# Order of the first group's inputs and products, masks on GpSimd, factor products one group later

## The chip, the cores and the metric

The kernel runs on one core of a Trainium2 chip: TensorE (PE) multiplies matrices into PSUM, VectorE (DVE), ScalarE (ACT) and GpSimd (POOL) work on tiles of 128 partitions, and SyncE (SP) issues most transfers. The engines run side by side and wait for each other only on semaphores. The metric is the device time of one execution in microseconds. Times of the profile count from the start of its span.

## What is computed

`x` is (128, 32, 512) in float32. Two layers are added to it in turn:

```python
# layer 0: b is the batch (4 x 256 rows in its own test, 128 x 32 here)
base  = einsum('bsi,oi->bso', x, W)                    # 512 x 512
low   = einsum('bsi,bir->bsr', x, lora_A[label[b]])    # rank 32, one of 5 matrices A
x     = x + base + einsum('bsr,or->bso', low, lora_B_w) * 0.5
# layer 1, for each of the 32 heads h: a causal convolution along 512 places
K     = 2 * Re( sum_n Ct[h, n] * exp(dtA[h, n] * l) )  # l = 0..511, 64 values of n
y     = irfft(rfft(x) * rfft(K)) + x * D[h]
x     = x + y * (place < length[b])
```

Products go in two parts: an operand is split into a high part in a rounded type and a low part (the operand less its high part), and three products hi x hi, lo x hi, hi x lo replace one in full precision.

## The kernel before

The 32 heads are handled in `G` = 8 groups of 4; a group's `x` is 4 chunks (`CH`) of 128 rows by 512 columns (4 heads x 128 tokens).

**First part, a group at a time.** `low_products` (L527 to L529) makes 4 x 3 products of `x` with the differences of A's matrices to the first. VectorE selects the row's label out of them (`select_low`, L699, L702), ScalarE and VectorE split the result into `low_stack` (L447, L448, L712). `y_products` (L535 to L537) makes 4 output blocks m, each of 4 x 3 products with W, into the banks `y_ps`; `times_b` (L542) adds the selected low part times B to a block. In groups 1 to 7 blocks 0 and 1 come first, and then `times_b` for both. ScalarE takes blocks 0 and 2 out of PSUM (`take_y`, L452), VectorE blocks 1 and 3 (L717). ScalarE makes the high part of the next group's `x` (L440), VectorE the low part (L676).

**Group 0 and W.** The first matrix of A is folded into W: four products of `a0` with `b_raw` (L559, `fold_ps`, one to a chunk of W, held in `low_ps[1]`, two banks of `k_bank` and `y_ps[3]`). GpSimd adds the unit matrix to a chunk's diagonal block (L286), VectorE adds half the fold product (`add_w`, L684), ScalarE makes the high part (L433), VectorE the low part (L690). The chunks come in `FOLD_ORDER` = 0, 3, 1, 2, so that the bank `y_ps[3]` becomes free first. TensorE does the folds, then all low products of group 0, then the W products chunk by chunk. VectorE makes the label masks (L741 to L747) between chunk 3 and `select_low(0)`. SP queues x's and W's chunks and the indices, ScalarE the transfers of A, `a0` and `b_raw` (L419 to L421).

**The convolution's kernel.** GpSimd works out its parameters (from L287 on), ScalarE applies tanh, exp and sin in group `FUNCS_G` = 3 (L501 to L505), GpSimd makes the factors, with VectorE's reciprocal in between (L779). Ahead of group `KPROD_G` = 5 TensorE multiplies the factors (L587, L590) into `k_bank`. ScalarE copies them to `k_sb` (L508) after `take_y` of block 0 of that group, SP stores them (L239) and reads them back as Toeplitz tiles `t_raw` (L245).

**Second part, a head at a time.** ScalarE makes the high part of a tile and a copy of its first block (L458, L460) and the high part of a head of x1 (L470), GpSimd the tile's low part (L410), VectorE that of x1 (L721); TensorE multiplies (L626 to L630); VectorE blends the result in by the length mask (L790); SP stores it. For the first heads this begins in group 7: ScalarE's queue there is tile and x1 of head 0, of head 1, then `stack_highs(7)`, `take_y` of block 0, heads 2 and 3, `take_y` of block 2. VectorE's is x1 of heads 0 and 1, `select_low(7)`, `split_stack(7)`.

Of the kernel before, what the change touches and what calls it, by code (L numbers as in the profile page):

```python
# [13 lines left out]
P = 128  # L14
H = 32
L = 512
CH = L // P
# [19 lines left out]
KPROD_G = 5  # L37
FOLD_ORDER = (0, 3, 1, 2)
# [6 lines left out]
def conditioned_residual(nc, xt, idx, w_t, a_t, a0_t, b_t, log_dt, ssm, d_skip, out):  # L45
    ctx = ExitStack()
    with ctx:
# [73 lines left out]

        x_load = [sem(f"x_load{g}") for g in range(G)]
        x_first = [sem(f"x_first{c}") for c in range(CH)]
        w_load = [sem(f"w_load{c}") for c in range(CH)]
        a_load = sem("a_load")
# [25 lines left out]
        x_lo_done = sem("x_lo_done")
        x_used = sem("x_used")
# [113 lines left out]
        def _(pool):  # L266
# [16 lines left out]
            for c in FOLD_ORDER:  # L283
# [131 lines left out]
        def _(act):  # L415
            s = nc.scalar

            def load_const():
                act.dma_start(a_raw[:], a_t).then_inc(a_load, 16)  # L419
                act.dma_start(a0[:], a0_t).then_inc(fold_load, 16)  # L420
                act.dma_start(b_raw[:], b_t).then_inc(fold_load, 16)  # L421

            def split_a_hi(c0, c1, n):
                act.wait_ge(a_diffed, n)
                s.copy(a_s[:, 0, c0:c1, :], a_diff[:, c0:c1, :]).then_inc(a_hi_done, 1)
# [5 lines left out]
            def split_w_hi(i):  # L431
                act.wait_ge(w_added, i + 1)
                s.copy(w_s[:, 0, FOLD_ORDER[i], :], w_raw[:, FOLD_ORDER[i], :]).then_inc(w_hi_done, 1)  # L433

# [55 lines left out]
            for g in range(1, G):  # L490
# [29 lines left out]
        def _(pe):  # L520
# [34 lines left out]

            pe.wait_ge(fold_load, 32)
# [5 lines left out]
            for c in range(CH):  # L562
                pe.wait_ge(x_hi_done, c + 1)
                pe.wait_ge(x_lo_done, c + 1)
                pe.wait_ge(a_lo_done, 1 if c == 0 else 2)
                last = low_products(0, c, c == 0, c == CH - 1)
            last.then_inc(low_done, 1)
            for i, c in enumerate(FOLD_ORDER):
                pe.wait_ge(w_lo_done, i + 1)
                for m in range(CH):  # L570
                    if i == 0 and m == 3:
                        pe.wait_ge(w_added, 2)
                    last = y_products(0, m, c, i == 0)
                    if i == CH - 1 and m == CH - 1:
                        last.then_inc(x_used, 1)
                    if i == CH - 1 and m > 0:
# [5 lines left out]
            for g in range(1, G):  # L582
# [11 lines left out]
                pe.wait_ge(x_lo_done, splits(g))  # L594
# [58 lines left out]
        def _(dve):  # L653
# [8 lines left out]
            def diff_a(c0, c1):  # L662
                n = c1 - c0
                v.tensor_tensor(a_diff[:, c0:c1, :].rearrange("p c (l r) -> p c l r", r=RANK),
                                a_raw[:, c0:c1, 1:NLAB, :],
                                a_raw[:, c0:c1, 0:1, :].to_broadcast([P, n, NLAB - 1, RANK]),
                                ALU.subtract).then_inc(a_diffed, 1)

            def split_a_lo(c0, c1, n):
                dve.wait_ge(a_hi_done, n)  # L670
                v.tensor_tensor(a_s[:, 1, c0:c1, :], a_diff[:, c0:c1, :], f32(a_s[:, 0, c0:c1, :]),
                                ALU.subtract).then_inc(a_lo_done, 1)

# [5 lines left out]
            def add_w(i):  # L679
                c = FOLD_ORDER[i]  # L680
                if i == 0:
                    dve.wait_ge(folded, 1)
                dve.wait_ge(w_plus, i + 1)
                v.scalar_tensor_tensor(w_raw[:, c, :], fold_ps[c], LORA_SCALING, w_raw[:, c, :],  # L684
                                       ALU.mult, ALU.add).then_inc(w_added, 1)

            def split_w_lo(i):
                c = FOLD_ORDER[i]
                dve.wait_ge(w_hi_done, i + 1)
                v.tensor_tensor(w_s[:, 1, c, :], w_raw[:, c, :], f32(w_s[:, 0, c, :]), ALU.subtract)\  # L690
                    .then_inc(w_lo_done, 1)
# [141 lines left out]
```

## Time and profile before

| | us |
|---|---|
| median of 3 runs (208.46 to 210.41) | 208.63 |
| the profiled execution | 208.16 |
| its span, first to last instruction | 206.3 |
| mean granted TensorE clock | 0.957 |

The profiled execution is 0.47 us below the median, and 1.86 us of it lie around the span. Engines wait for semaphores, and a row of the timeline ends with the idle time ahead of it and with what ended that. Clock 1.00 is 2.4 GHz, 0.50 is 1.2 GHz.

### The profile page before, as it was taken

To read this page: it belongs to the slowest core of one execution; us is meant where nothing else is said; L and a number is where in the kernel's file an instruction comes from. 1 tells how busy PE (TensorE), PEld (TensorE's weight loads), DVE (VectorE), ACT (ScalarE), POOL (GpSimd) and SP (SyncE) were. 2 spreads that over 40 slices of the span, in tenths; PEclk is the share of its full clock that TensorE was granted. 3 is DMA by queue.
4 is the path that set the end of the run, shared out by engine and by line. 5 is a ranking of instruction groups with operands and counts; after the bars stand their busy time and mean duration, and the time that the engine had idled before them with its cause. 6 is when DMAs were issued, how large, how long until landed. Compare 5 with 4: busy or idle time off the path is not lost.

```text
span 206.3 us, 2642 instructions
## 1 busy us (share of the span) xinstructions
PE 190.9 (93%) x902; PEld 157.6 (76%) x902; DVE 131.2 (64%) x166; ACT 88.8 (43%) x159; POOL 95.5 (46%) x125
## 2 busy tenths in 40 slices
PE   6496799999999999927999999999999999999994
PEld 2184688888788888814688888888899999999994
DVE  0689688539537248150055373476399999999983
ACT  2620752340343942230004522527277777777720
POOL 1166889999000074892000000505177777777730
PEclk9799699999999999995599999999999999999999
DMA  6899891000000000000000191100079888978734
GB/s 198 306 387 370 326 380 40 0 0 0 5 0 0 0 0 0 3 2 0 0 0 2 40 308 73 51 0 0 3 209 305 267 304 288 306 283 264 273 149 158
DMA packets 13262, 27.33 MB, mean 132 GB/s; under 512 B 2466, under 2 KB 3010, under 8 KB 12354
## 3 DMA queue, kind: packets, MB, share of 16 engines
q1 hardware_dynamic: 12818, 26.52, 37.4%
q10 hardware_dynamic: 432, 0.66, 0.9%
q8 instruction: 7, 0.11, 0.2%
q14 instruction: 5, 0.04, 0.1%
HBM read 18.69 MB, written 8.47 MB: 132 GB/s over the span
## 4 chain that ended last, share of the span: by engine, by line
PE 81%; DVE 8%; POOL 5%; DMA 3%; ACT 1%; issue 1%; ACTq 0%; POOLq 0%
PE y_ps L535 12%; PE y_ps L536 12%; PE y_ps L537 12%; PE y_ps L628 8%; PE y_ps L629 8%; PE y_ps L630 8%; POOL phase L304 4%; PE low_ps L527 3%; PE y_ps L626 3%; PE low_ps L528 3%; PE y_ps L542 3%; PE low_ps L529 3%; DMA b_raw<-in_b_t 3%; PE k_bank L587 2%; DVE low_sel L702 2%; DVE xs L676 1%
## 5 line engine op out<-in xcount | busy, mean ns | idle before, releaser
L410 POOL TENSOR_TENSOR t_s<-t_raw,t_s 128x512 fp32r<-128x512 f32 x32 | 41.8, 1306 | 62.8 <-ACT t_s L458 62.8
L535 PE MATMUL y_ps<-xs,w_s 128*128 128x512 f32 x128 | 50.6, 395 | 3.1 <-DVE w_s L690 3.1
L537 PE MATMUL y_ps<-xs,w_s 128*128 128x512 f32 x128 | 50.5, 394 | 0.0
L536 PE MATMUL y_ps<-xs,w_s 128*128 128x512 f32 x128 | 50.4, 394 | 0.0
L721 DVE TENSOR_TENSOR xs<-x_all,xs 128x512 fp32r<-128x512 f32 x32 | 37.3, 1164 | 2.1 <-ACT xs L470 2.0
L628 PE MATMUL y_ps<-xs,t_s 128*128 128x256 f32 (+2 forms) x96 | 34.9, 363 | 0.0
L717 DVE COPY x_all<-y_ps 128x512 f32<-128x512 f32 x16 | 11.1, 691 | 35.3 <-PE y_ps L542 35.2
L629 PE MATMUL y_ps<-xs,t_s 128*128 128x256 f32 (+2 forms) x96 | 32.3, 336 | 0.0
L630 PE MATMUL y_ps<-xs,t_s 128*128 128x256 f32 (+2 forms) x96 | 32.1, 335 | 0.0
L535 PEld LDWEIGHTS y_ps<-xs,w_s 128*128 128x128 f32 x128 | 24.4, 191 | 8.8 <-DVE w_s L690 3.5
L536 PEld LDWEIGHTS y_ps<-xs,w_s 128*128 128x128 f32 x128 | 24.4, 191 | 5.3
L537 PEld LDWEIGHTS y_ps<-xs,w_s 128*128 128x128 f32 x128 | 24.3, 190 | 5.3
L458 ACT CAST t_s<-t_raw 128x512 fp32r<-128x512 f32 x32 | 20.0, 624 | 16.5 <-PE y_ps L626 16.5
L790 DVE COPY_PREDICATED x_all<-len_mask,y_ps 128x512 f32<-128x512 int32 (+1 forms) x32 | 23.5, 735 | 3.1 <-PE y_ps L626 3.1
L676 DVE TENSOR_TENSOR xs<-x_all,xs 128x1024 fp32r<-128x1024 f32 (+1 forms) x18 | 22.9, 1284 | 2.3 <-ACT xs L440 2.0
L447 ACT CAST low_stack<-low_sel 32x512 fp32r<-32x512 f32 x8 | 5.0, 619 | 42.1 <-DVE low_sel L702 42.1
L470 ACT CAST xs<-x_all 128x512 fp32r<-128x512 f32 x32 | 19.7, 617 | 1.5 <-PE y_ps L537 1.5
L628 PEld LDWEIGHTS y_ps<-xs,t_s 128*128 128x128 f32 x96 | 18.1, 189 | 1.5
L629 PEld LDWEIGHTS y_ps<-xs,t_s 128*128 128x128 f32 x96 | 18.2, 189 | 1.4
L630 PEld LDWEIGHTS y_ps<-xs,t_s 128*128 128x128 f32 x96 | 18.0, 188 | 1.3
L452 ACT COPY x_all<-y_ps 128x512 f32<-128x512 f32 x16 | 9.4, 585 | 22.1 <-PE y_ps L542 22.1
L440 ACT CAST xs<-x_all 128x1024 fp32r<-128x1024 f32 x14 | 14.0, 1048 | 10.4 <-PE y_ps L537 10.4
(121 smaller groups left out, 247.8 us busy)
## 6 DMA issues: line engine op xcount, KB each, us to landing
t_raw<-k_pad SPq DMA_DIRECT2D x32, 256.0 KB, 4.7
out<-x_all SPq DMA_DIRECT2D x31, 256.0 KB, 3.6
x_all<-in_xt SPq DMA_DIRECT2D x7, 1024.0 KB, 6.7
x_all<-in_xt SPq DMA_DIRECT2D x4, 256.0 KB, 5.5
w_raw<-in_w_t SPq DMA_DIRECT2D x4, 256.0 KB, 7.5
a_raw<-in_a_t ACTq DMA_DIRECT2D x1, 320.0 KB, 4.6
b_raw<-in_b_t ACTq DMA_DIRECT2D x1, 256.0 KB, 6.1
out<-x_all SPq DMA_DIRECT2D x2, 128.0 KB, 1.7
```

What stands on the lines that cost most here:

```text
L410: g.tensor_tensor(t_s[:, 1, k % TS, :], t_raw[:, k % TR, ::-1], f32(t_s[:, 0, k % TS, :]), ALU.subtract).then_inc(t_lo_done, 1)
L458: s.copy(t_s[:, 0, k % TS, :], t_raw[:, k % TR, ::-1]).then_inc(t_hi_done, 1)
L470: s.copy(xs[:, 0, h % XS, :], x1_head(h)).then_inc(x1_hi_done, 1)
L535: mm(o, w_s[:, 0, c, w], hi, start=first, stop=False)
L536: mm(o, w_s[:, 1, c, w], hi, start=False, stop=False)
L537: return mm(o, w_s[:, 0, c, w], lo, start=False, stop=False)
L628: mm(y, t_hi, hi, start=lag == 0, stop=False)
L629: mm(y, t_lo, hi, start=False, stop=False)
L630: last = mm(y, t_hi, lo, start=False, stop=lag == last_chunk)
L676: v.tensor_tensor(xs_part(1, g, c0, c1), x_part(g, c0, c1), f32(xs_part(0, g, c0, c1)), ALU.subtract).then_inc(x_lo_done, 1)
L721: v.tensor_tensor(xs[:, 1, h % XS, :], x1_head(h), f32(xs[:, 0, h % XS, :]), ALU.subtract).then_inc(x1_lo_done, 1)
L790: v.copy_predicated(x1_head(h)[:, c0 * P:c1 * P], len_mask[:, c0:c1, :] .rearrange("p c b -> p (c b)"), o).then_inc(blended, 1)
```

## The change

- **Transfers.** All inputs come from SP's queue, in this order: x chunk 0, A's chunk 0, `a0`, `b_raw`, W0, x chunk 1, A's other chunks, x chunks 2 and 3, W1, the indices, W2, W3, then group 1 and the rest as before. ScalarE issues none.
- **W.** The order is 0, 1, 2, 3. Chunk 0 goes in two pieces of 256 columns. ScalarE copies the fourth fold product out of `y_ps[3]` into `k_sb`, which is not yet in use.
- **TensorE in group 0.** Low products of chunk 0, the folds, W products of chunk 0, low products of chunks 1 to 3, W products of chunks 1 to 3.
- **GpSimd** takes over from VectorE the difference of A's chunks 1 to 3 and its low part, the low part of x chunk 3 of group 0, and the label masks. They stand among its additions to W's diagonal: W0, A, x, W1, masks, W2, W3.
- **VectorE** does `select_low(0)` after W2 instead of before it.
- **The convolution's kernel.** `KPROD_G` is 6. `RECIP_G` = 4 keeps the reciprocal in its group. Sin comes ahead of `take_y` of block 0 in group 3.

```diff
-KPROD_G = 5
-FOLD_ORDER = (0, 3, 1, 2)
+KPROD_G = 6
+RECIP_G = 4
+PIECES = ((0, 0, 256), (0, 256, 512), (1, 0, 512), (2, 0, 512), (3, 0, 512))
...
             load_first(0)
+            sp.dma_start(a_raw[:, 0, :, :], a_t[:, 0, :, :]).then_inc(a_load[0], 16)
+            sp.dma_start(a0[:], a0_t).then_inc(fold_load, 16)
+            sp.dma_start(b_raw[:], b_t).then_inc(fold_load, 16)
+            load_w(0)
             load_first(1)
-            load_w(FOLD_ORDER[0])
+            sp.dma_start(a_raw[:, 1:CH, :, :], a_t[:, 1:CH, :, :]).then_inc(a_load[1], 16)
             load_first(2)
             load_first(3)
+            load_w(1)
...
-            for c in FOLD_ORDER[1:]:
-                load_w(c)
+            load_w(2)
+            load_w(3)
...
+            plus_one(0)
+            rest = slice(1, CH)
+            pool.wait_ge(a_load[1], 16)
+            g.tensor_tensor(a_diff[:, rest, :].rearrange("p c (l r) -> p c l r", r=RANK),
+                            a_raw[:, rest, 1:NLAB, :],
+                            a_raw[:, rest, 0:1, :].to_broadcast([P, CH - 1, NLAB - 1, RANK]),
+                            ALU.subtract).then_inc(a_diffed_rest, 1)
+            pool.wait_ge(a_hi_done, 2)
+            g.tensor_tensor(a_s[:, 1, rest, :], a_diff[:, rest, :], f32(a_s[:, 0, rest, :]),
+                            ALU.subtract).then_inc(a_lo_rest, 1)
+            pool.wait_ge(x_hi_done, CH)
+            g.tensor_tensor(xs_part(1, 0, CH - 1, CH), x_part(0, CH - 1, CH),
+                            f32(xs_part(0, 0, CH - 1, CH)), ALU.subtract).then_inc(x_lo_last, 1)
+            plus_one(1)
+            pool.wait_ge(idx_load, 16)
+            lab_f = idx_f[:, 0, :]
+            step(g.tensor_copy(idx_f[:], idx_i[:]))
+            step(g.tensor_scalar(lab_neg[:], lab_f, 0.0, float(NLAB), ALU.is_lt, ALU.mult))
+            step(g.tensor_tensor(lab_f, lab_f, lab_neg[:], ALU.add))
+            step(g.tensor_scalar(lab_f, lab_f, 0.0, float(NLAB - 1), ALU.max, ALU.min))
+            g.tensor_scalar(lab_first[:], lab_f, 1.0, 1.0, ALU.is_equal, ALU.mult).then_inc(lab_masks, 1)
+            for l in range(2, NLAB):
+                g.tensor_scalar(lab_mask[:, l, :], lab_f, float(l), 1.0, ALU.is_equal, ALU.mult)\
+                    .then_inc(lab_masks, 1)
+            plus_one(2)
+            plus_one(3)
...
-            load_const()
             split_first_hi(0)
-            split_a_hi(0, 1, 1)
+            split_a_hi(0, 1, a_diffed)
+            split_w_hi(0)
+            split_w_hi(1)
+            act.wait_ge(folded, 1)
+            s.copy(fold_kept_sb, fold_ps[3]).then_inc(fold_kept, 1)
             split_first_hi(1)
-            split_a_hi(1, CH, 2)
+            split_a_hi(1, CH, a_diffed_rest)
             split_first_hi(2)
             split_first_hi(3)
-            split_w_hi(0)
-            split_w_hi(1)
             split_w_hi(2)
             split_w_hi(3)
+            split_w_hi(4)
             stack_highs(0)
...
+            low_products(0, 0, True, False)
+
             pe.wait_ge(fold_load, 32)
             for c in range(CH):
                 rows = slice(c * RANK, (c + 1) * RANK)
                 last = mm(fold_ps[c], a0[rows, :], b_raw[rows, :], start=True, stop=True)
             last.then_inc(folded, 1)
+            for m in range(CH):
+                pe.wait_ge(w_lo_done, 1 + m // 2)
+                if m == CH - 1:
+                    pe.wait_ge(fold_kept, 1)
+                y_products(0, m, 0, True)
+            pe.wait_ge(a_lo_rest, 1)
+            for c in range(1, CH):
...
+                last = low_products(0, c, False, c == CH - 1)
             last.then_inc(low_done, 1)
-            for i, c in enumerate(FOLD_ORDER):
-                pe.wait_ge(w_lo_done, i + 1)
+            for c in range(1, CH):
+                pe.wait_ge(w_lo_done, 2 + c)
...
+            add_w(0)
+            add_w(1)
+            split_w_lo(0)
+            split_w_lo(1)
             split_x_lo(0, 1, 2, 2)
-            split_a_lo(1, CH, 2)
-            add_w(0)
             split_x_lo(0, 2, 3, 3)
...
             add_w(2)
             split_w_lo(2)
             add_w(3)
             split_w_lo(3)
+            dve.wait_ge(lab_masks, NLAB - 1)
+            select_low(0)
+            add_w(4)
+            split_w_lo(4)
             split_stack(0)
```

## Rows read from the trace of the kernel before

**Rows 1.** The page, part 1: busy us, share of the span, instructions.

```profile
PE 190.9 (93%) x902; PEld 157.6 (76%) x902; DVE 131.2 (64%) x166; ACT 88.8 (43%) x159; POOL 95.5 (46%) x125
```

**Rows 2.** Timeline of PE, group 0: start, us, engine, line, idle before.

```profile
7.78 1.22 PE L559 MATMUL low_ps<-b_raw,a 32*128 32x512 f32 x1 [3.20 <-DMA b_raw<-in_b_t]
...
8.79 1.06 PE L559 MATMUL low_ps<-b_raw,a 32*128 32x512 f32 x1
...
21.91 0.79 PE L535 MATMUL y_ps<-xs,w_s 128*128 128x512 f32 x1 [3.06 <-DVE w_s L690]
...
29.78 0.39 PE L527 MATMUL low_ps<-xs,a_s 128*128 128x512 f32 x1
```

**Rows 3.** Timeline of PE, end of group 4 to the Toeplitz part.

```profile
88.32 0.39 PE L542 MATMUL y_ps<-low_stack,b_stack 96*128 96x512 f32 x1
93.99 1.22 PE L587 MATMUL k_bank<-phase 128*128 128x256 f32 x2 [5.28 <-POOLq L404]
...
100.68 0.80 PE L527 MATMUL low_ps<-xs,a_s 128*128 128x512 f32 x1
...
116.60 0.40 PE L527 MATMUL low_ps<-xs,a_s 128*128 128x512 f32 x1
...
131.22 0.40 PE L527 MATMUL low_ps<-xs,a_s 128*128 128x512 f32 x1
...
139.40 0.63 PE L542 MATMUL y_ps<-low_stack,b_stack 96*128 96x512 f32 x2
...
145.84 0.39 PE L628 MATMUL y_ps<-xs,t_s 128*128 128x512 f32 x1
```

**Rows 4.** Stretches: us; busy PE, PEld, DVE, ACT, POOL; clock; DMA share, GB/s.

```profile
21.90:24.60 2.70, 2.69 (x6) 2.15 (x7) 1.94 (x3) 2.07 (x4) 2.27 (x6) 0.50 0.99 401
...
94.00:100.60 6.60, 6.60 (x16) 3.92 (x16) 0.00 (x0) 0.00 (x0) 0.00 (x0) 0.50 0.00 0
100.70:103.10 2.40, 2.40 (x7) 1.92 (x7) 0.00 (x0) 0.00 (x0) 0.00 (x0) 0.50 0.00 0
...
9.00:13.50 4.50, 4.50 (x20) 3.06 (x15) 3.57 (x5) 1.24 (x2) 2.11 (x5) 0.77 1.01 403
```

**Rows 5.** Timeline of ACT, groups 5 to 7.

```profile
111.07 1.02 ACT L508 COPY k_sb<-k_bank 128x1024 f32<-128x1024 f32 x1
...
125.21 0.59 ACT L452 COPY x_all<-y_ps 128x512 f32<-128x512 f32 x1 [1.37 <-PE y_ps L542]
...
128.93 0.62 ACT L458 CAST t_s<-t_raw 128x512 fp32r<-128x512 f32 x1
```

**Rows 6.** Timeline of SP's queue, and the tile `t_raw` from 110 to 152 us.

```profile
116.83 14.46 SPq L245 DMA_DIRECT2D t_raw<-k_pad  x9
...
DMA to landing us min/median/max: 3.0/4.8/5.7
```

**Rows 7.** Timeline of DVE, group 0's end and group 7.

```profile
25.89 2.51 DVE L676 TENSOR_TENSOR xs<-x_all,xs 128x1024 fp32r<-128x1024 f32 x2 [0.25 <-ACT xs L440]
...
133.16 1.23 DVE L721 TENSOR_TENSOR xs<-x_all,xs 128x512 fp32r<-128x512 f32 x1 [0.46 <-ACT xs L470]
134.32 0.67 DVE L699 TENSOR_TENSOR low_sel<-low_ps,lab_first 32x512 f32<-32x512 f32 x1
...
138.02 0.68 DVE L712 TENSOR_TENSOR low_stack<-low_sel,low_stack 32x512 fp32r<-32x512 f32 x1 [0.69 <-ACT low_stack L447]
```

**Rows 8.** Groups of ACT and POOL (mean ns), then single lines (min/median/max ns).

```profile
L433 ACT CAST w_s<-w_raw 128x512 fp32r<-128x512 f32 x4 | 2.5, 620 | 11.0 <-DVE w_raw L684 11.0
...
L410 POOL TENSOR_TENSOR t_s<-t_raw,t_s 128x512 fp32r<-128x512 f32 x32 | 41.8, 1306 | 62.8 <-ACT t_s L458 62.8
...
L286 POOL TENSOR_TENSOR w_raw<-w_raw,ident x4: 462/695/865, 7.4 to 12.4; 128x128 f32<-128x128 f32 x4
...
L304 POOL TENSOR_TENSOR e_p<-e_p,e_r x6: 319/325/841, 19.7 to 24.7; 128x64 f32<-128x64 f32 x6
```

**Rows 9.** Waits: who for whom, us in total, times, longest.

```profile
POOL tmp L304 <- ACT phase L505: 20.8, 1, 20.8
```

More of the change, by code:

```diff
@@ L124, in conditioned_residual @@
         w_load = [sem(f"w_load{c}") for c in range(CH)]
-        a_load = sem("a_load")
+        a_load = [sem(f"a_load{i}") for i in range(2)]
         fold_load = sem("fold_load")
@@ L148, in conditioned_residual @@
         dve_own = sem("dve_own")
-        masks = sem("masks")
+        lab_masks = sem("lab_masks")
+        len_masks = sem("len_masks")
         x_hi_done = sem("x_hi_done")
         x_lo_done = sem("x_lo_done")
+        x_lo_last = sem("x_lo_last")
         x_used = sem("x_used")
@@ L282, in _, with plus_one @@
             pool.wait_ge(ident_done, 1)
-            for c in FOLD_ORDER:
+            def plus_one(c):
                 d = slice(c * P, c * P + P)
@@ L416, in _, with split_a_hi @@
             s = nc.scalar
[L418 to L424, printed above, removed]
+            def split_a_hi(c0, c1, diffed):
+                act.wait_ge(diffed, 1)
                 s.copy(a_s[:, 0, c0:c1, :], a_diff[:, c0:c1, :]).then_inc(a_hi_done, 1)
@@ L431, in split_w_hi @@
             def split_w_hi(i):
+                c, first, last = PIECES[i]
                 act.wait_ge(w_added, i + 1)
-                s.copy(w_s[:, 0, FOLD_ORDER[i], :], w_raw[:, FOLD_ORDER[i], :]).then_inc(w_hi_done, 1)
+                s.copy(w_s[:, 0, c, first:last], w_raw[:, c, first:last]).then_inc(w_hi_done, 1)
             def split_x_hi(g, half):
@@ L560, in _ @@
             last.then_inc(folded, 1)
-            for c in range(CH):
-                pe.wait_ge(x_hi_done, c + 1)
-                pe.wait_ge(x_lo_done, c + 1)
-                pe.wait_ge(a_lo_done, 1 if c == 0 else 2)
-                last = low_products(0, c, c == 0, c == CH - 1)
+            for m in range(CH):
[5 more added lines that the diff above has]
+            for c in range(1, CH):
+                pe.wait_ge(x_hi_done, c + 1)
+                if c < CH - 1:
+                    pe.wait_ge(x_lo_done, c + 1)
+                else:
+                    pe.wait_ge(x_lo_last, 1)
+                last = low_products(0, c, False, c == CH - 1)
             last.then_inc(low_done, 1)
-            for i, c in enumerate(FOLD_ORDER):
-                pe.wait_ge(w_lo_done, i + 1)
+            for c in range(1, CH):
+                pe.wait_ge(w_lo_done, 2 + c)
                 for m in range(CH):
[L571 to L574, printed above, removed]
+                    last = y_products(0, m, c, False)
+                    if c == CH - 1 and m == CH - 1:
                         last.then_inc(x_used, 1)
-                    if i == CH - 1 and m > 0:
+                    if c == CH - 1 and m > 0:
                         if m == 1:
@@ L679, in add_w @@
             def add_w(i):
[L680 to L685, printed above, removed]
+                c, first, last = PIECES[i]
+                fold = fold_ps[c] if c < CH - 1 else fold_kept_sb
+                dve.wait_ge(folded if c < CH - 1 else fold_kept, 1)
+                dve.wait_ge(w_plus, c + 1)
+                v.scalar_tensor_tensor(w_raw[:, c, first:last], fold[:, first:last], LORA_SCALING,
+                                       w_raw[:, c, first:last], ALU.mult, ALU.add).then_inc(w_added, 1)
             def split_w_lo(i):
-                c = FOLD_ORDER[i]
+                c, first, last = PIECES[i]
                 dve.wait_ge(w_hi_done, i + 1)
-                v.tensor_tensor(w_s[:, 1, c, :], w_raw[:, c, :], f32(w_s[:, 0, c, :]), ALU.subtract)\
-                    .then_inc(w_lo_done, 1)
+                v.tensor_tensor(w_s[:, 1, c, first:last], w_raw[:, c, first:last],
+                                f32(w_s[:, 0, c, first:last]), ALU.subtract).then_inc(w_lo_done, 1)
             def select_low(g):
@@ L762, in _ @@
             for c in range(CH):
-                v.tensor_scalar(len_mask[:, c, :], len_f, place[:, c:c + 1], None, ALU.is_gt)\
-                    .then_inc(masks, 1)
+                v.tensor_scalar(len_mask[:, c, :], idx_f[:, 1, :], place[:, c:c + 1], None, ALU.is_gt)\
+                    .then_inc(len_masks, 1)
             take_y(0, 1)
@@ L776, in _ @@
                     split_x_lo(g + 1, 2, 4, splits(g + 1))
-                if g == KPROD_G - 1:
+                if g == RECIP_G:
                     dve.wait_ge(k_den, 1)
@@ L784, in _ @@
                 take_y(g, 3)
-            dve.wait_ge(masks, NLAB - 1 + CH)
+            dve.wait_ge(len_masks, CH)
             def blend(h, o, c0, c1, n):
```

49 lines of the change are left out of this document (18 added, 31 removed).

## The prediction

> **What bounds the kernel now.** Read the page's table of engines first: TensorE is busy 190.9 of 206.3 us [rows 1], so a gain must come from the places where it waits, or runs below full clock. The timeline of PE shows three waits. At the start it waits for `b_raw` (3.20 us) and, with all of group 0's low products and half of its W products done, for the third W piece (3.06 us, at 21.91); group 1 starts at 29.78 [rows 2]. The third wait is 5.28 us, at 93.99: the kernel's factor products ahead of group 5 wait for GpSimd's factors [rows 3]. The view by stretches adds the granted clock: a mean of 0.77 from 9.0 to 13.5, after the first wait, 0.50 (1.2 GHz) from 21.9 to 24.6, after the second, and 0.50 from 94.0 to 103.1, after the third, though the engine was busy throughout [rows 4]. From 116.60 to 145.84 the timeline shows no idle time of PE: group 6 takes 131.22 - 116.60 = 14.62 us, group 7 ends and the Toeplitz part runs from 145.84 to the end, 60.5 us [rows 3]. The change leaves that part's work alone, so I sum what happens before it.
>
> **Factor products moved from group 5 to group 6.** Group 4's last product starts at 88.32, and group 5's low products could start at about 88.55 (such products follow each other at 0.23 us, the rest of their 0.39 overlaps) [rows 3].
> - The wait goes, 93.99 - 88.55 = 5.4 us: the factors, ready at 93.99, are now asked for after group 5, at 88.55 + 14.62 = 103.2 [rows 3], with 9.2 us to spare. Sin, moved ahead of one copy of ScalarE, works inside that slack, and so I cost it at nothing; without the slack it would be worth that copy, 0.59 us [rows 5].
> - The products take 100.68 - 93.99 = 6.69 us at half clock [rows 3]. After unbroken work they should meet full clock: at least half, 3.35 us, at most 6.69 again. I take 3.5, near the lower end, as the products beside them halve (0.43 to 0.23 us). Gain 3.2.
> - Group 5's first low products run 2.4 us at 0.50 [rows 4]; at full clock that is 1.2 us less. Gain 1.2.
> Together 9.8 us: group 6's low products begin near 106.7 (call it U) instead of 116.60.
>
> **What is late next: the Toeplitz tiles.** Behind the products stands a chain which had slack and is now a group closer to its reader. ScalarE copies `k_sb` after `take_y` of m = 0 of the same group. In group 6 that `take_y` starts 125.21 - 116.60 = 8.6 us after the low products, so the copy starts near U + 9.1 and ends, 1.02 us later, at U + 10.1 [rows 3, 5]. SP then issues eight stores and, 116.83 - 112.09 = 4.74 us after the copy's end, the first load of `t_raw`; a load lands 3.0 to 5.7 us after its issue [rows 5, 6]; the first of eight queued ones is near the low end, I take 3.4, and 0.85 for the next. So `t_raw` 0 is there at U + 10.1 + 4.74 + 3.4 = U + 18.3. ScalarE reaches `split_t_hi(0)` after group 6's last `take_y`, at 128.93 - 116.60 = U + 12.3 [rows 5]. It waits 6 us, and behind it in ScalarE's queue stand `split_x1_hi(0)`, the same pair for head 1, and then `stack_highs(7)`, for which TensorE waits in `times_b(7, 0)`.
> From U + 18.3: high part, far block and x1 of head 0 to about U + 19.6, of head 1 to U + 20.9 (0.62 us each, the far block 0.2). VectorE, in its own order, subtracts x1 of head 1 (1.23 us in this stretch, to U + 22.1), selects group 7's low part and reaches the end of `split_stack` after 138.02 + 0.68 - 134.32 = 4.4 us [rows 7], at U + 26.5. TensorE wants it 139.40 - 131.22 = 8.2 us after group 7 begins, at U + 14.6 + 8.2 = U + 22.8 [rows 3]. New wait: 3.7 us (3.3 to 5 by the landing time).
> The 3.06 us wait was followed by 2.7 us at 0.50 [rows 2, 4], so I charge half of that: 1.3 us (0 if the clock stays up). Net of the factor part: 9.8 - 3.7 - 1.3 = 4.8 us gained.
>
> **Group 0 and its inputs.** One queue brings x0, A's first chunk, `a0`, `b_raw`, W0: by the tiles' sizes 671 KB up to `b_raw`, where two queues sharing the rate had moved about 1310: 640 KB less, or 1.6 us at 403 GB/s [rows 4]. So `b_raw` is in near 6.1 instead of 7.78. Three low products of chunk 0 come first; their operands are split from x0 and A's chunk, and I take 6.1 to 6.8 for them (TensorE is then idle for 1.5 us instead of 3.2, and I take full clock), and the fold products, 2.1 us at half clock [rows 2], take 1.05: folded at 7.9, where it was 9.85. That head start of 2 us then runs through a longer chain.
> - VectorE and ScalarE treat W0 in two pieces of 256 columns (estimates of 0.42 and 0.40 us, half and a fixed part of the 0.68 and 0.62 of 512 columns), ScalarE saves the fourth fold product (0.6) and makes the high parts of x chunk 1, A's rest (0.5) and x chunks 2 and 3, 0.56 apart: done at 12.1 [rows 7, 8].
> - GpSimd now does the low part of chunk 3 (128x512: 1.3 us, to 13.4), W1's diagonal (128x128: 0.46 to 0.87; taken 0.5, to 13.9), eight mask instructions, and only then W2's diagonal. A two-input instruction of 64 columns takes 0.32 us, 0.84 when disturbed [rows 8]; I take 0.3 for a mask of 128 columns and 0.4 to 0.5 for the cast and the sum, 3.0 us in all, so W2's diagonal is done at 17.5. Eight at 0.24 are the lower bound, 1.9 us; with all eight disturbed by 0.5 us it is 7.
> - VectorE's add for W2 waits for that, with `select_low(0)` behind it: add 0.69, ScalarE 0.62, subtract 0.69, select 3.0, add for W3 0.69, ScalarE 0.62: 24.0. Then ScalarE makes two stack parts and b (0.63 each, 25.9) and x of group 1 (1.0 for the first half), VectorE the two low halves, 2.5 us [rows 7]: 29.4. TensorE's last W3 products end at about 28.5, a group's W and b work of 3.7 us after 24.75. Group 1 starts near 29.5; it was 29.78.
> So the start gains 0.3 us. Between its own bounds it gains 1.4 (masks at 1.9) or loses 3.7. The rest costs nothing: GpSimd's parameter work starts 4.7 us later, but GpSimd sits idle for 20.8 us behind it until ScalarE's Sin [rows 9]; `RECIP_G` keeps the reciprocal in its place; x of group 1 comes after the same bytes as before, and is asked for at 25.9.
> The trace shows GpSimd instructions of one form at 0.46 and at 0.87 us [rows 8]. The Trainium skill (SBUF — State Buffer, Who interferes with whom) says that a VectorE instruction with two SBUF inputs and a GpSimd instruction that reads SBUF exclude each other until the first is done. By that the two subtractions of VectorE that fall into GpSimd's chain would add up to 1.4 us, and the start would lose 1.1 instead of gaining 0.3, and the forecast would be 204.9.
>
> **The sum.** Gained 5.4 + 3.2 + 1.2 + 0.3, lost 3.7 + 1.3: 5.1 us. The profiled execution took 208.16 (span 206.3 and 1.86 around it), so 203.06; the median is 208.63, 0.47 higher, so the forecast is **203.5**.
>
> **Rivals.**
> 1. *The tiles come in time.* Then neither the 3.7 us wait nor its clock appears: 203.5 - 5.0 = 198.5. For it: before, ScalarE had not to wait for them at all [rows 5]. Against it: against its reader the copy moves back by a whole group, 14.6 us, and the slack was 128.93 - 116.83 - 3.4 = 8.7 us.
> 2. *The clock falls in the factor products too.* Rows show 0.50 through all 6.6 busy us of them [rows 4], so they do not raise it, and it may be that they lower it. They then cost 6.7 instead of 3.5 us: 206.7. Against it: dense work runs right up to them. The Trainium skill (TensorE: Matmul & The Clock Gate, Part 1) has the clock follow how busy the engine was; by that, busy products would keep it and the sum stands, but the trace, 0.50 at 6.60 of 6.60 us busy, does not bear the rule out for these products.
> 3. *GpSimd becomes the bound of the start; slower.* Eleven GpSimd instructions, from chunk 3's low part to W2's diagonal, stand in a row ahead of W2. If each is disturbed as the dearest rows are (0.87 for 0.46, 0.84 for 0.32), that is 11 x 0.5 = 5.5 us: 209.0. It decides from 0.46 us each on, where the 5.1 us are used up. Against it: VectorE has only two subtractions with two operands in SBUF to do in that stretch.
>
> **How the numbers follow.** Forecast 0.66, rival 1 0.12, rival 2 0.12, rival 3 and half-way cases of it 0.10. The range leaves out rival 1 and the worse part of rival 3: 200.6 (the forecast less the clock's 1.3, the start's best, 1.1 more, and 0.4 for the earliest landing) to 206.8 (rival 2). A measurement of this kernel can tell about 1%, that is 206.5 and below for faster: 0.66 + 0.12 and half of rival 2, 0.84; within 1%: the other half and the milder half of rival 3, 0.12; slower 0.04.
>
> **What would show it.** Right: no wait ahead of the factor products, which stand after group 5 at clock 1.0 and take about 3.5 us; a wait of some 6 us of ScalarE's `split_t_hi` for `t_raw`, and one of 3 to 5 us of TensorE at group 7's first `b_stack` product, with 0.5 clock after it; group 1's first low product at 28.4 to 31, preceded by a wait for x's low part or W3's. Wrong: group 7 without that wait (rival 1), clock 0.50 in the factor products (rival 2), group 1 beginning after 33 with W2's diagonal late on GpSimd (rival 3).

## The result, and the profile after

| us | before | after |
|---|---|---|
| median, both timed side by side (8 runs each) | 208.93 | 206.77 |
| lowest and highest | 208.01, 210.46 | 205.76, 207.39 |
| ratio after to before, 95% interval | | 0.9875 [0.9829, 0.992] |
| profiled execution, its span | 208.16, 206.3 | 206.61, 204.5 |

The kernel is 2.2 us faster where 5.1 were forecast. The ratios here and below leave out runs more than 1.5% above a kernel's fastest; the medians do not, so that in a kernel whose runs spread the two need not agree.

The page of the changed kernel, part 1, in the order of [rows 1]:

```profile
PE 190.2 (93%) x902; PEld 156.9 (77%) x902; DVE 130.1 (64%) x157; ACT 89.0 (44%) x161; POOL 105.0 (51%) x136
```

The timeline of PE, changed kernel, at the places of [rows 2, 3] (start, us, engine, line, operation, out<-in, and the idle time ahead of it with its releaser):

```profile
21.91 0.50 PE L579 MATMUL y_ps<-xs,w_s 128*128 128x512 f32 x1 [2.83 <-DVE w_s L733]
...
26.77 0.64 PE L579 MATMUL y_ps<-xs,w_s 128*128 128x512 f32 x1 [1.81 <-DVE w_s L733]
...
32.16 0.39 PE L571 MATMUL low_ps<-xs,a_s 128*128 128x512 f32 x1
...
90.85 0.40 PE L571 MATMUL low_ps<-xs,a_s 128*128 128x512 f32 x1
...
105.47 0.60 PE L642 MATMUL k_bank<-phase 128*128 128x256 f32 x2
...
109.14 0.50 PE L571 MATMUL low_ps<-xs,a_s 128*128 128x512 f32 x1
...
123.88 0.40 PE L571 MATMUL low_ps<-xs,a_s 128*128 128x512 f32 x1
...
135.93 0.95 PE L586 MATMUL y_ps<-low_stack,b_stack 96*128 96x512 f32 x2 [3.71 <-DVE low_stack L755]
...
144.00 0.39 PE L683 MATMUL y_ps<-xs,t_s 128*128 128x512 f32 x1
```

These rows hold the whole difference. From top to bottom: group 1 begins at 32.16 instead of 29.78, which loses 2.4 us. Group 5 begins at 90.85 with no idle time ahead of it, the factor products at 105.47 with none either, and group 7 at 123.88: from group 5's possible start to group 7's it takes 33.0 us, where it took 131.22 - 88.55 = 42.7 [rows 3], which gains 9.6. Group 7 takes 144.00 - 123.88 = 20.1 us instead of 14.6, with a new wait of 3.71 in it, which loses 5.5. Sum: 9.6 - 2.4 - 5.5 = 1.7, and the Toeplitz part begins 1.84 us earlier (the 0.1 between is in groups 1 to 4).

The view by stretches, changed kernel (columns as in [rows 4]):

```profile
26.80:30.10 3.30, 3.30 (x8) 2.64 (x9) 2.65 (x4) 2.95 (x5) 2.87 (x6) 0.53 1.00 417
...
105.50:109.10 3.60, 3.60 (x17) 2.21 (x15) 1.92 (x2) 1.99 (x2) 0.00 (x0) 1.00 0.00 0
135.90:139.30 3.40, 3.37 (x9) 2.68 (x10) 1.65 (x2) 2.81 (x7) 1.63 (x2) 0.55 0.00 0
```

The factor products run at full clock, 1.00, where they stood at 0.50. Near half clock stand W's last products of group 0, behind two waits, and group 7's behind the new one.

The timeline of POOL, changed kernel, at the start:

```profile
11.63 1.72 POOL L318 TENSOR_TENSOR xs<-x_all,xs 128x512 fp32r<-128x512 f32 x1
13.32 0.45 POOL L305 TENSOR_TENSOR w_raw<-w_raw,ident 128x128 f32<-128x128 f32 x1
13.72 0.39 POOL L323 CAST idx_f<-idx_i 128x256 f32<-128x256 int32 x1
14.20 0.67 POOL L324 TENSOR_SCALAR lab_neg<-idx_f 128x128 f32<-128x128 f32 x1
14.96 0.46 POOL L325 TENSOR_TENSOR idx_f<-idx_f,lab_neg 128x128 f32<-128x128 f32 x1
15.51 0.97 POOL L326 TENSOR_SCALAR idx_f<-idx_f 128x128 f32<-128x128 f32 x1
16.56 0.66 POOL L327 TENSOR_SCALAR lab_first<-idx_f 128x128 f32<-128x128 f32 x1
17.18 1.97 POOL L329 TENSOR_SCALAR lab_mask<-idx_f 128x128 int32<-128x128 f32 x3
19.23 0.86 POOL L305 TENSOR_TENSOR w_raw<-w_raw,ident 128x128 f32<-128x128 f32 x2
```

The eight mask instructions (L323 to L329) run from 13.72 to 19.15, 5.4 us, where 3.0 were taken. A comparison, or a maximum with a minimum, takes 0.66 to 0.97 us, not 0.3. W2's diagonal comes behind them, and VectorE's addition for W2 waits for it. The timeline of DVE, changed kernel, start and group 7:

```profile
19.79 0.69 DVE L727 SCALAR_TENSOR_TENSOR w_raw<-k_bank,w_raw 128x512 f32<-128x512 f32 x1 [3.82 <-POOL w_raw L305]
...
28.77 2.52 DVE L719 TENSOR_TENSOR xs<-x_all,xs 128x1024 fp32r<-128x1024 f32 x2 [0.25 <-ACT xs L482]
...
128.72 2.85 DVE L764 TENSOR_TENSOR xs<-x_all,xs 128x512 fp32r<-128x512 f32 x2 [3.95 <-ACT xs L512]
131.49 0.67 DVE L742 TENSOR_TENSOR low_sel<-low_ps,lab_first 32x512 f32<-32x512 f32 x1
...
135.10 0.68 DVE L755 TENSOR_TENSOR low_stack<-low_sel,low_stack 32x512 fp32r<-32x512 f32 x1 [0.68 <-ACT low_stack L489]
```

The chain of group 7 begins on ScalarE, changed kernel:

```profile
127.34 0.62 ACT L500 CAST t_s<-t_raw 128x512 fp32r<-128x512 f32 x1 [5.65 <-DMA t_raw<-k_pad]
```

It waits 5.65 us for the first Toeplitz tile, and VectorE's select for group 7 (131.49) comes only after both heads' x1.

### The profile page after: what moved, and what is told of

Its sections match the earlier page's. It is cut to its first block, busy times and chain, and to the rows that moved or that the text cites. A ratio compares the mean times of both kernels' runs of the same rounds, so it can differ in the third digit from the quotient of the medians.

```text
span 204.5 us, 2652 instructions
## 1 busy us (share of the span) xinstructions
PE 190.2 (93%) x902; PEld 156.9 (77%) x902; DVE 130.1 (64%) x157; ACT 89.0 (44%) x161; POOL 105.0 (51%) x136
## 4 chain that ended last, share of the span: by engine, by line
PE 78%; DVE 5%; POOL 4%; ACT 4%; DMA 4%; issue 3%; SPq 1%; DVEq 0%
PE y_ps L579 12%; PE y_ps L580 12%; PE y_ps L581 12%; PE y_ps L683 8%; PE y_ps L684 8%; PE y_ps L685 8%; PE y_ps L586 4%; PE y_ps L681 3%; PE low_ps L571 3%; PE low_ps L572 3%; PE low_ps L573 3%; DVE low_sel L745 2%; DMA t_raw<-k_pad 2%; SPq L257 1%; DMA x_all<-in_xt 1%
## 5 line engine op out<-in xcount | busy, mean ns | idle before, releaser
L456 POOL TENSOR_TENSOR t_s<-t_raw,t_s 128x512 fp32r<-128x512 f32 x32 | 42.3, 1324 | 58.1 <-ACT t_s L500 58.1
L579 PE MATMUL y_ps<-xs,w_s 128*128 128x512 f32 x128 | 52.2, 408 | 6.3 <-DVE w_s L733 6.3
L580 PE MATMUL y_ps<-xs,w_s 128*128 128x512 f32 x128 | 51.7, 404 | 0.0
L581 PE MATMUL y_ps<-xs,w_s 128*128 128x512 f32 x128 | 51.6, 403 | 0.0
L764 DVE TENSOR_TENSOR xs<-x_all,xs 128x512 fp32r<-128x512 f32 x32 | 38.0, 1188 | 5.7 <-ACT xs L512 5.5
L579 PEld LDWEIGHTS y_ps<-xs,w_s 128*128 128x128 f32 x128 | 25.2, 197 | 13.7 <-DVE w_s L733 8.3
L580 PEld LDWEIGHTS y_ps<-xs,w_s 128*128 128x128 f32 x128 | 25.2, 197 | 5.5
L581 PEld LDWEIGHTS y_ps<-xs,w_s 128*128 128x128 f32 x128 | 25.0, 195 | 5.6
```

The source lines that it names most:

```text
L456: g.tensor_tensor(t_s[:, 1, k % TS, :], t_raw[:, k % TR, ::-1], f32(t_s[:, 0, k % TS, :]), ALU.subtract).then_inc(t_lo_done, 1)
L579: mm(o, w_s[:, 0, c, w], hi, start=first, stop=False)
L580: mm(o, w_s[:, 1, c, w], hi, start=False, stop=False)
L581: return mm(o, w_s[:, 0, c, w], lo, start=False, stop=False)
L764: v.tensor_tensor(xs[:, 1, h % XS, :], x1_head(h), f32(xs[:, 0, h % XS, :]), ALU.subtract).then_inc(x1_lo_done, 1)
```

## The experiments

**1. The new start alone.** The changed kernel with `KPROD_G` set back; Sin keeps its new place.

```diff
-KPROD_G = 6
+KPROD_G = 5
```

> The changed kernel with KPROD_G = 5: the new start alone, the factor products ahead of group 5 as before (Sin's new place stays). Theory: the start loses 2.4 us and nothing makes up for it, since GpSimd's factors hang on the reciprocal in group 4, which moves with the start: a wait of about 5.3 us ahead of the factor products at half clock, no wait in group 7, 2.0 to 2.6 us slower than before, about 211. Rival: the factors do not move with the start, and the wait ahead of them swallows the start's loss: within 0.5 us of before.

Measured 211.19 us (210.86 to 211.45), ratio 1.0097 [1.008, 1.0114]. Group 1 begins at 32.55, and the wait for the factors is back at 5.28 us. Alone, the new start costs about 1%, 2.1 us. The start differs from one execution to the next: in the traces with GpSimd's masks ahead of W2 (the changed kernel, experiments 1, 5 and 6) group 1 begins between 31.31 and 32.55, in those with the old start (the kernel before, experiments 2, 7 and 10) between 28.28 and 29.78. So 2.4 us is the loss of one pair of traces; every new start is later than every old one, by 1.5 to 4.3 us.

**2. The factor part alone.** The kernel before, old start and all, with `take_y` of block 0 behind Sin in group 3.

```diff
-KPROD_G = 5
+KPROD_G = 6
+RECIP_G = 4
...
-                take_y(g, 0)
+                take_y(g, 0)
...
-                if g == KPROD_G - 1:
+                if g == RECIP_G:
```

> The kernel before with the factor part of the change alone (KPROD_G = 6, the reciprocal left in group 4, Sin ahead of take_y). Theory: the forecast's terms for this part stand: 5.4 + 3.0 + 1.3 us gained, 3.7 + 1.4 lost to the wait for the tiles and the clock after it, 4.5 us faster than before with a range of 4.0 to 5.2, about 204.3. Rival (the two parts are not independent, the start's loss hides part of the factors' gain): 2 to 3 us faster only.

Measured 204.26 us (203.8 to 204.7), ratio 0.9766 [0.9745, 0.9787]. Factor products at 103.06 to 106.73 without a wait, group 7's new wait 3.83 us. So the factor part is worth 4.9 us (2.34% of the 209.1 measured beside it) against the 4.8 of the prediction, and the two parts add up: 204.3 + 2.1 = 206.4, where both together give 206.8.

**3. W2's and W3's diagonals ahead of the masks**, on GpSimd as before.

```diff
             plus_one(1)
+            plus_one(2)
+            plus_one(3)
             pool.wait_ge(idx_load, 16)
...
-            plus_one(2)
-            plus_one(3)
```

> The changed kernel, with GpSimd adding W2's and W3's diagonal ahead of the label masks instead of behind them; nothing else differs. Theory: the eight mask instructions (5.4 us on GpSimd, 13.7 to 19.2) hold up W2. Then W2's diagonal is done near 14.2 instead of 19.7, VectorE's add for W2 starts right behind W1's (near 16.0), select_low(0) still waits for the masks (near 20.1), W3's low part ends near 25.1 instead of 26.7 and group 1 starts at 29.7 to 30.3 instead of 32.16: 1.9 to 2.4 us faster than the changed kernel, about 204.5. Rival: W2 is late because its transfer or the one queue is late; then GpSimd waits for W2's transfer at the new place, the add stays near 19.8 and nothing is gained. Second rival: the factor part moves with it and takes the gain back; then group 1 starts earlier and the total stays at 206.8.

Measured 206.45 us (205.23 to 208.22), ratio 0.9878 [0.9822, 0.9934]: no gain that can be told. In its profile VectorE adds W2 at 15.73 already, but its select then waits 2.53 us for the last mask, and TensorE 3.67 us for W3. Group 1 begins at 30.74, 1.4 us earlier, with TensorE at a mean clock of 0.61 from 26.3 to 30.7. And what was gained is lost later. The profiled run, 208.22, was the slowest of the four: group 2 takes 1.9 us more than the 14.62 of a group without a wait, and group 7, behind a wait of 3.73 us, takes 1.4 more than in the changed kernel (21.47 for 20.12). TensorE's wait in group 2, in the timeline of PE of this version:

```profile
55.34 0.70 PE L586 MATMUL y_ps<-low_stack,b_stack 96*128 96x512 f32 x2 [1.64 <-DVE low_stack L755]
```

VectorE's instruction ahead of it, in the timeline of DVE:

```profile
52.02 3.18 DVE L755 TENSOR_TENSOR low_stack<-low_sel,low_stack 32x512 fp32r<-32x512 f32 x1 [0.69 <-ACT low_stack L489]
```

GpSimd's at that time, in the timeline of POOL:

```profile
49.93 4.73 POOL L350 TENSOR_TENSOR phase<-phase,t_raw 128x2112 f32<-128x2112 f32 x1
```

VectorE's subtraction takes 3.18 us where it takes 0.68 undisturbed, and it ends 0.5 us after GpSimd's long instruction, at 55.20. Experiments 7 to 10 come back to this.

**4. The masks on VectorE.** The block of eight instructions moved behind its splits of x.

```diff
-            step(g.tensor_copy(idx_f[:], idx_i[:]))
...
+            dve.wait_ge(idx_load, 16)
+            step(v.tensor_copy(idx_f[:], idx_i[:]))
...
+            v.tensor_scalar(lab_first[:], lab_f, 1.0, None, ALU.is_equal).then_inc(lab_masks, 1)
```

> The changed kernel, with the label masks made by VectorE again, between the low part of x chunk 2 and the add for W1, where VectorE is idle from 12.2 to 13.9; GpSimd makes none. Theory: masks of 1.9 us on VectorE end near 14.1, W2's diagonal is ready near 14.3, select_low(0) ends near 21.2, W3's low part near 23.3 and group 1 starts near 28.1 instead of 32.16: about 4 us faster than the changed kernel, 202.8. Rival (the transfers' order sets the start): no change, 206.8. Rival (the clock sets the start, not the masks): group 1 gains no more than the 0.9 us that lie between the end of x's low part and group 1, about 205.9.

Measured 206.45 us (204.1 to 207.75), ratio 0.9892 [0.9847, 0.9937]. VectorE makes the masks in 2.7 us (12.42 to 15.11), and group 1 begins at 28.53, 3.6 us earlier than in the changed kernel: the place of the loss was right. The median hardly shows it. The profiled run, 204.1, was the fastest; its group 2 has no wait, but group 7, behind a wait of 3.76 us, takes 21.43 us where the changed kernel's takes 20.12, so 1.3 us more is lost to the clock there. What the three other runs lost has no trace.

**5. What a mask instruction costs.** The changed kernel with ten more 128x128 instructions in GpSimd's idle stretch behind the parameters; their results are not used.

```diff
+            for _ in range(2):
+                step(g.tensor_scalar(lab_neg[:], ident[:], 1.0, 1.0, ALU.is_equal, ALU.mult))
+                step(g.tensor_scalar(lab_neg[:], ident[:], 1.0, 1.0, ALU.is_lt, ALU.mult))
+                step(g.tensor_scalar(lab_neg[:], ident[:], 0.0, 4.0, ALU.max, ALU.min))
+                step(g.tensor_scalar(lab_neg[:], ident[:], 1.0, 1.0, ALU.mult, ALU.add))
+                step(g.tensor_tensor(lab_neg[:], ident[:], ident[:], ALU.mult))
```

> The changed kernel with ten more 128x128 instructions on GpSimd behind the parameter chain's first part, where GpSimd waits for other things: twice each of a tensor_scalar with is_equal and mult, is_lt and mult, max and min, mult and add, and of a tensor_tensor mult. Their results are not used. It asks what made the masks 5.4 us long where the forecast took 3.0. If the instructions' own form is the cost: is_equal 0.66, max with min 0.97, is_lt 0.67 here too, also where VectorE does nothing at that moment, and the arithmetic form (mult, add) shorter, near 0.3. If it was disturbance by VectorE's work at that place: all near 0.3 to 0.4 where VectorE is idle, and longer only where it is busy. Time: that of the changed kernel, 206 to 208, as the stretch is idle on GpSimd; up to 5 us more if what GpSimd does behind it was nearer the path than it looks.

Measured 207.6 us (one run). The timeline of POOL of this version:

```profile
58.25 0.66 POOL L395 TENSOR_SCALAR lab_neg<-ident 128x128 f32<-128x128 f32 x1 [0.20 <-POOL t_raw L350]
58.99 0.65 POOL L396 TENSOR_SCALAR lab_neg<-ident 128x128 f32<-128x128 f32 x1
59.72 0.64 POOL L397 TENSOR_SCALAR lab_neg<-ident 128x128 f32<-128x128 f32 x1
60.44 0.30 POOL L398 TENSOR_SCALAR lab_neg<-ident 128x128 f32<-128x128 f32 x1
60.82 0.40 POOL L399 TENSOR_TENSOR lab_neg<-ident 128x128 f32<-128x128 f32 x1
...
62.05 1.70 POOL L396 TENSOR_SCALAR lab_neg<-ident 128x128 f32<-128x128 f32 x1
```

The timeline of DVE beside it:

```profile
61.10 0.69 DVE L766 COPY x_all<-y_ps 128x512 f32<-128x512 f32 x1 [3.25 <-PE y_ps L592]
62.01 1.23 DVE L725 TENSOR_TENSOR xs<-x_all,xs 128x1024 fp32r<-128x1024 f32 x1 [0.22 <-ACT xs L488]
```

L395 is the comparison for equality, L396 less-than, L397 maximum and minimum, L398 multiply and add. VectorE is idle from 57.85 to 61.10, so the first five are undisturbed: comparing forms take 0.64 to 0.66 us, the arithmetic form 0.30. The form is the cost. Only 0.3 of the 5.4 us of masks is disturbance (0.97 for 0.64 in L326). The second less-than, with a two-operand subtraction of VectorE just begun, takes 1.70: it is 1.05 us longer, and ends 0.51 after VectorE's 1.23.

**6. Group 7's stacking ahead of the splits of the tiles.** In the changed kernel, on both engines.

```diff
+                stack_highs(g)
+                if g == G - 1:
-                else:
                     for h in range(2):
                         split_t_hi(h)
                         split_x1_hi(h)
-                stack_highs(g)
...
-                else:
-                    split_x1_lo(0)
-                    split_x1_lo(1)
                 select_low(g)
                 split_stack(g)
+                if g == G - 1:
+                    split_x1_lo(0)
+                    split_x1_lo(1)
```

> The changed kernel with one thing moved: for group 7, ScalarE's stack_highs and VectorE's select and split of the low parts stand ahead of the splits of the input tile's first two heads. My theory: TensorE's wait of 3.71 us in times_b(7,0) is there only because stack_highs(7) stands behind t_hi(0), which waits 5.65 us for the tile's transfer. Then this wait is gone (under 0.3 us), the stretch behind it (135.8 to 139.1 in the changed kernel, at 0.56) runs at full clock (about 1.4 us more), and the Toeplitz part starts near 138.9 instead of 144.0: 201.7 us, 5 under the changed kernel. Rival: the tile's splits, now later, are late themselves, and the first Toeplitz products wait for them: part of the 5 us comes back as a wait behind 139, and the time is 203.5 to 206. Second rival: the clock falls without the wait: 203 us.

Measured 200.88 us (200.07 to 201.33), ratio 0.9575 [0.9518, 0.9632]. The timeline of PE of this version, `times_b(7, 0)` and the Toeplitz part's first product:

```profile
132.04 0.63 PE L586 MATMUL y_ps<-low_stack,b_stack 96*128 96x512 f32 x2
...
138.47 0.39 PE L683 MATMUL y_ps<-xs,t_s 128*128 128x512 f32 x1
```

The view by stretches, where the clock had stood near half (columns as in [rows 4]):

```profile
131.00:139.00 8.00, 8.00 (x37) 6.55 (x36) 6.56 (x7) 6.13 (x15) 6.37 (x4) 1.00 0.25 88
```

No wait, full clock, and the Toeplitz part 5.5 us earlier than at 144.00, the price of the late tile in the changed kernel's trace. Neither rival shows: the tiles' splits are in time though they come later.

**7 and 8. This with either start.** Experiment 2 and experiment 4, each with experiment 6's edit.

> The kernel before with the factor part of the change (factor products ahead of group 6, reciprocals and Sin ahead to match) and with group 7's stacking ahead of the splits of the input tile; its start is the old one. If the terms of the factor part add up, as they did when measured at 204.3 us with the stall of group 7 left in, then without that stall (3.8 us and some 1.3 of clock) it is 199.2 us, range 198.5 to 200.5. If the tile's splits become late instead, 201 to 203.

> The changed kernel with the label masks made by VectorE and with group 7's stacking ahead of the splits of the input tile. With the masks on VectorE the first group's low products began at 28.5 instead of 32.2; by the sum of the two, 201.7 - 3.6 = 198.1 us. Rival, from the two runs with an earlier start so far: the start's gain is given back in group 2, where VectorE's and GpSimd's long instructions hold each other up, and by the clock behind that wait: 200 to 202 us. Against the version with the old start (199.2) the first theory says faster by 1, the rival slower by 1 to 3.

Measured 200.01 us (198.6 to 200.96), ratio 0.9533 [0.9461, 0.9604], and 200.72 us (197.44 to 202.02), ratio 0.9479 [0.9371, 0.9586]. The sums, 199.2 and 198.1, lie within the runs, but their runs spread by 2.4 and 4.6 us, and both profiles show a wait in group 2: 1.89 us with a clock of 0.50 from 54.5 to 57.8 in the old start's, 2.60 in the other, which is the profile of a run of 201.35 us. TensorE's, in the timeline of PE of the version with masks on VectorE:

```profile
55.59 0.70 PE L576 MATMUL y_ps<-low_stack,b_stack 96*128 96x512 f32 x2 [2.60 <-DVE low_stack L745]
```

GpSimd's long instruction ahead of it, in the timeline of POOL:

```profile
45.35 4.76 POOL L340 TENSOR_TENSOR phase<-phase,t_raw 128x2112 f32<-128x2112 f32 x1
```

VectorE's beside that, in the timeline of DVE:

```profile
45.76 5.43 DVE L709 TENSOR_TENSOR xs<-x_all,xs 128x1024 fp32r<-128x1024 f32 x1 [0.22 <-ACT xs L472]
```

VectorE's subtraction, 1.23 us alone, starts 0.41 after GpSimd's instruction and ends 1.08 after it: 5.43.

**9 and 10. GpSimd's long instruction in four pieces**, in the versions of experiments 8 and 7.

```diff
-            tt(phase[:], phase[:], whole, ALU.subtract)
+            piece = phase.shape[1] // 4
+            for i in range(4):
+                part = slice(i * piece, (i + 1) * piece)
+                tt(phase[:, part], phase[:, part], whole[:, part], ALU.subtract)
```

> The version with the masks on VectorE and group 7's stacking first, and in it GpSimd's 128x2112 subtraction of the parameter chain cut into four of 128x528. In that version TensorE waited 2.60 us in group 2 because VectorE's 128x1024 subtraction took 5.43 us (1.23 alone) behind GpSimd's one instruction of 4.76. Theory: an instruction of the one engine with two inputs in SBUF holds the other's for its whole length; then a piece of 1.2 us holds VectorE's for at most 1.2, it takes at most 2.5 us, the wait in group 2 is gone, the profiled span falls from 199.4 to 196.8 and the median from 200.7 to about 198. Rival: the two share a port at a lower rate whatever the length of an instruction; then VectorE's work stays as late as it was, TensorE's wait in group 2 stays above 2 us and the time at 200 to 201.

> The version with the old start, the factor part and group 7's stacking first, and in it the same 128x2112 subtraction in four of 128x528. There TensorE waited 1.89 us in group 2 and its clock stood near half from 54.5 to 57.8 behind it (some 1.6 us). Theory of the hold for an instruction's length: both are gone, the span falls from 198.7 to about 195.2 and the median from 200.0 to about 197.5. Rival of the shared rate: wait and clock stay, 200. In either case the spread of the runs (198.6 to 201.0) should shrink if the hold is its source.

Measured 197.65 us (197.23 to 197.79, 6 runs), ratio 0.943 [0.939, 0.9471], with the masks on VectorE, and 198.07 us (195.75 to 198.63, 6 runs), ratio 0.9436 [0.9387, 0.9485], with the old start. The timeline of DVE of the first:

```profile
44.51 1.22 DVE L712 TENSOR_TENSOR xs<-x_all,xs 128x1024 fp32r<-128x1024 f32 x1 [0.22 <-ACT xs L475]
...
50.07 1.63 DVE L748 TENSOR_TENSOR low_stack<-low_sel,low_stack 32x512 fp32r<-32x512 f32 x1 [0.69 <-ACT low_stack L482]
```

The four pieces, in its timeline of POOL:

```profile
44.62 6.53 POOL L340 TENSOR_TENSOR phase<-phase,t_raw 128x528 f32<-128x528 f32 x4
```

VectorE's instruction is at 1.22, and TensorE does not wait in group 2. But this trace does not show that the pieces did it. Experiment 4 has the same group 2 with GpSimd's instruction in one piece, and TensorE does not wait there either. Its timeline of DVE:

```profile
44.50 1.22 DVE L709 TENSOR_TENSOR xs<-x_all,xs 128x1024 fp32r<-128x1024 f32 x1 [0.22 <-ACT xs L472]
```

Its timeline of POOL:

```profile
44.60 5.75 POOL L340 TENSOR_TENSOR phase<-phase,t_raw 128x2112 f32<-128x2112 f32 x1
```

VectorE began 0.10 us ahead of GpSimd there, and it was GpSimd that took longer, 5.75 for 4.76. In experiment 9 VectorE began 0.11 ahead, in experiment 8 0.41 behind. Which of the two begins first moves with group 1, which began at 28.53, 28.57 and 29.94 in these three. In experiment 9 the last piece even holds `low_stack` for 0.95 us; in experiment 4 the rest of the one instruction held it for 0.16.

The version with the old start does show what the pieces do, as VectorE begins behind GpSimd in both. Uncut, in experiment 7, the timelines of POOL and of DVE:

```profile
42.88 4.76 POOL L305 TENSOR_TENSOR phase<-phase,t_raw 128x2112 f32<-128x2112 f32 x1
```

```profile
44.04 4.68 DVE L677 TENSOR_TENSOR xs<-x_all,xs 128x1024 fp32r<-128x1024 f32 x1 [0.21 <-ACT xs L441]
```

In pieces, in experiment 10:

```profile
43.10 6.41 POOL L305 TENSOR_TENSOR phase<-phase,t_raw 128x528 f32<-128x528 f32 x4
```

```profile
44.25 1.26 DVE L680 TENSOR_TENSOR xs<-x_all,xs 128x1024 fp32r<-128x1024 f32 x1 [0.22 <-ACT xs L444]
```

VectorE begins 1.15 us behind GpSimd both times. Uncut it ends at 48.72, 1.08 after GpSimd's instruction; in pieces it ends at 45.51, 1.08 after the first piece (43.10 to 44.43), and the second piece is held instead (2.19 for 1.33). So the hold lasts as long as the instruction that began first, and the rival, a port shared at a lower rate, is out. The four pieces take 6.41 us instead of 4.76. TensorE's wait falls from 1.89 to 0.71 us; what is left stands behind `low_stack` at 2.26 us, beside the next two-operand instruction of GpSimd (128x1024), which was not cut.

What the pieces are worth in time is not shown: the intervals of experiments 8 and 9 overlap, and those of 7 and 10 too. Nor is the hold shown as the source of the spread: six runs lie within 0.6 us where four lay within 4.6, but with the old start six still lie within 2.9. The Toeplitz part begins 3.75 us earlier in the profile of experiment 9 than in that of experiment 8; 2.5 of it lie in group 2 and 1.4 ahead of group 1, where nothing was changed. Between the two starts these runs show no difference (0.943 and 0.9436).

The masks' loss does show in the time where group 2 has no wait: experiment 9 is 3.2 us faster than experiment 6 (197.65 for 200.88, intervals apart), and its group 1 begins 3.55 us earlier (28.57 for 32.12). The pieces are a second difference between the two, but in these traces they gain nothing: group 2 takes 14.92 us with them and 14.62 without. The changed start with the pieces was not run.

## Why the prediction was right and wrong

**The step that failed is the start: "I take 0.3 for a mask of 128 columns and 0.4 to 0.5 for the cast and the sum, 3.0 us in all", and with it "the start gains 0.3 us".** It lost 2.4. The chain was the right one: W2's diagonal behind the masks, VectorE's addition behind it, the select behind that. The size was wrong. The masks took 5.4 us, because the comparing form costs 0.65 us at 128x128 (experiment 5); the row from which 0.3 was taken is of another operation and of 64 columns [rows 8]. The terms as given, six at 0.3 and two at 0.4 to 0.5, also make 2.6 to 2.8 and not 3.0. W2's addition starts at 19.79 instead of 17.5, and x's low part ends at 28.77 + 2.52 = 31.3 instead of 29.4, 1.9 late. The rest was not in the sum: behind waits of 2.83 and 1.81 us W3's products ran at 0.53, so that TensorE itself, not x, was last and started group 1 at 32.16, another 0.9. With 0.1 between 29.4 and 29.5 these make 1.9 + 0.9 - 0.1 = 2.7, what the start missed by. The bounds given for the masks, 1.9 to 7 us, held the 5.4, and the loss bound of 3.7 us the 2.4; the value inside them was the poor choice. (By its own terms the range of the forecast should end at 200.7 and 206.7, each 0.1 from what it says.) The time of 206.77 lies at the upper end of that range, which was put there for rival 2, and rival 2 did not come: that it lies there is luck.

**The wait for the factors** went, as forecast, and what lay in the way went with it: 9.6 us measured for 9.8. The products took 109.14 - 105.47 = 3.67 us at clock 1.00, taken 3.5. Rival 2 is out.

**The late tile.** Copy, stores and loads came as worked out: ScalarE waited 5.65 us (forecast 6), TensorE 3.71 (forecast 3.7). Rival 1 is out. The clock behind the wait cost 5.50 - 3.71 = 1.8 us, taken 1.3. That size is not settled by one trace: reckoned in the same way, behind waits of 3.7 to 4.0 us, it cost 1.8 in experiment 2 and 3.0 to 3.1 in experiments 3, 4 and 5. Experiment 6, which changed both queues at once, shows that wait and clock hang on their order.

**Rival 3**, GpSimd as bound of the start, came true half way, by another mechanism than it named: not disturbance of each instruction by 0.5 us, but the form of six of them. From these terms: 9.6 + 0.1 - 2.4 - 5.5 = 1.8 us of the span.

**The rule on VectorE and GpSimd.** The prediction gave up to 1.4 us at the start by it; the traces show 0.3 us in the masks there and 0.4 in chunk 3's low part (1.72 for 1.3), which still ended at 13.35, where 13.4 was forecast. It also acts in group 2, which the prediction did not look at: GpSimd's parameters, their long instruction 5.7 us later than before (48.20 for 42.49), were costed at nothing because GpSimd is idle behind them [rows 9], without asking beside whose instructions they come to lie. In the changed kernel's trace they did cost nothing, its group 2 takes 14.62 us, but only because VectorE's subtraction began 0.10 us ahead of GpSimd (48.10) and took 1.22: that is luck, as experiments 3, 7 and 8 lost 1.9 to 3.8 us there. The rows show one engine's instruction lasting until just after the other's (5.43 for 1.23, 3.18 for 0.68 on VectorE, 1.70 for 0.65 on GpSimd). The Trainium skill (SBUF — State Buffer, Who interferes with whom) says that the two exclude each other and that the order of issue decides who is blocked; these traces agree with both (0.10 us ahead VectorE took 1.22, 0.41 behind 5.43). So these two engines wait for each other here without a semaphore too, other than the first section has it.

## What to carry to other kernels

Price an instruction that moves to another engine by a row of that engine with the same operation and form; if there is none, put it alone into an idle stretch and read its row. When a producer is moved closer to its reader, follow the reader's queue: work that waits for a transfer belongs behind work that doesn't, and that order was worth 5.5 us here against 1.8 for the whole change. Work that is off the path by its own slack can still hold up another engine while it runs; cutting it into pieces shortened that hold (4.68 to 1.26 us for VectorE's subtraction in experiments 7 and 10), though what it saves in time was not shown.

## What the runs showed of the hardware

- On GpSimd, 128x128 in float32: is_equal, is_lt and max with min in a two-operation instruction 0.64 to 0.66 us, multiply with add 0.30, a two-operand product 0.40. On VectorE the equal-to mask, with one operation, took 0.22 to 0.23 us (experiment 4).
- A VectorE subtraction with both operands in SBUF and a GpSimd instruction held each other up; the one that began later waited for the end of the other: VectorE's 0.68 became 3.18 and 1.23 became 5.43, and begun 0.10 us earlier than GpSimd it stayed at 1.22, with GpSimd's 4.76 at 5.75.
- The factor products ran at clock 1.00 when dense work came right ahead of them (105.47), and stayed at 0.50 through 6.6 busy us when a wait of 5.28 did [rows 4]: they kept the clock that they found.
- Behind waits of TensorE of nearly one length (3.71 and 3.76 us) the lower clock cost 1.8 us once and 3.0 another time; what makes the difference was not tried.
